# Four transposes in a block, or one before each three products, in the tile loop of an attention and mixture-of-experts kernel

**Profile.** The page is one execution under the profiler, slowest core; times in us unless marked ns, Lnnn a source line. Parts: engine busy times, 40 slices in busy tenths (PEclk is TensorE's granted clock), DMA queues, the critical chain, the costliest instruction groups (busy, mean ns, idle before and its releaser), DMA issues.

```text
span 1210.4 us, 26080 instructions
## 1 busy us (share of the span) xinstructions
PE 1134.2 (94%) x7573; PEld 1036.3 (86%) x7574; DVE 1006.5 (83%) x2517; ACT 805.2 (67%) x1197; POOL 405.3 (33%) x409
## 2 busy tenths in 40 slices
PE   5989999999999999999999995399999999999994
PEld 3679999999999999999999984288888888888884
DVE  5677899999999999999999976488878888787882
ACT  4778777777777777777777742266666666666661
POOL 3111121212222222222222111355565464555553
PEclk9789999999999999999999997599999999999998
DMA  9242444453535353535353314223543555444430
GB/s 267 30 66 42 73 68 79 63 82 63 83 62 84 61 81 66 84 62 83 61 83 63 51 23 126 88 38 52 149 87 68 155 143 140 99 110 90 94 49 4
DMA packets 64005, 99.00 MB, mean 82 GB/s; under 512 B 11703, under 2 KB 38328, under 8 KB 63906
## 3 DMA queue, kind: packets, MB, share of 16 engines
q0 software_dynamic: 35824, 52.58, 28.1%
q1 hardware_dynamic: 28082, 45.19, 13.3%
HBM read 216.36 MB, written 19.10 MB: 195 GB/s over the span
## 4 chain that ended last, share of the span: by engine, by line
PE 80%; DMA 11%; DVE 3%; issue 3%; ACT 1%; POOL 0%; POOLq 0%; DVEq 0%; ACTq 0%
PE bank L1185 15%; PE bank L1443 13%; PE bank L1289 10%; PE bank L1290 10%; PE bank L1288 10%; DMA out<-ysc,cidx 9%; PE bank L1457 8%; PE bank L1314 8%; PE bank L1319 4%; PE bank L1218 2%; PE bank L1340 1%; PE bank L1206 1%; DMA lists<-expert_lists,list_row 0%; DMA expert_lists<-tok,posi 0%; PE bank L1247 0%
## 5 line engine op out<-in xcount | busy, mean ns | idle before, releaser
L1288 PE MATMUL bank<-V,pc 128*128 128x258 f32 x1024 | 310.0, 303 | 0.0
L1289 PE MATMUL bank<-V,pc 128*128 128x258 f32 x1024 | 290.8, 284 | 0.0
L1290 PE MATMUL bank<-V,pc 128*128 128x258 f32 x1024 | 288.3, 282 | 0.0
L1443 PE MATMUL bank<-wup,xT 128*128 128x512 f32 x948 | 241.1, 403 | 0.9 <-DVE xT L1093 0.9
L522 ACT ACTIVATE pc<-bank 128x512 fp32r<-128x512 f32 x256 | 152.5, 596 | 118.5 <-PE bank L1185 113.6
L1443 PEld LDWEIGHTS bank<-wup,xT 128*128 128x128 f32 x948 | 174.6, 191 | 36.3 <-DVE xT L1093 1.3
L496 POOL DMA_INDIRECT out<-ysc,cidx x79 | 141.9, 1797 | 176.9 <-DMA out<-ysc,cidx 94.3
L856 DVE TENSOR_TENSOR pc<-bank,pc 128x512 fp32r<-128x512 f32 x256 | 175.8, 687 | 25.1 <-ACT pc L522 22.7
L1290 PEld LDWEIGHTS bank<-V,pc 128*128 128x128 f32 x1024 | 195.0, 190 | 0.0
L1289 PEld LDWEIGHTS bank<-V,pc 128*128 128x128 f32 x1024 | 194.9, 190 | 0.0
L1288 PEld LDWEIGHTS bank<-V,pc 128*128 128x128 f32 x1024 | 193.1, 189 | 0.1
(11 more groups left out here) (162 smaller groups left out, 1627.8 us busy)
## 6 DMA issues: line engine op xcount, KB each, us to landing
wexp<-in_L_ffn_w SPq DMA_DIRECT2D x243, 512.0 KB, 9.4
adjb<-in_adj POOLq DMA_DIRECT2D x128, 256.0 KB, 4.9
token_rows<-xrow SPq DMA_DIRECT2D x32, 130.0 KB, 5.9
E<-in_x SPq DMA_DIRECT2D x8, 512.0 KB, 9.0
xin<-in_x SPq DMA_DIRECT2D x32, 128.0 KB, 5.5
out<-xin SPq DMA_DIRECT2D x32, 128.0 KB
xg<-token_rows,gidx POOLq DMA_INDIRECT x79, 3.4
out<-ysc,cidx POOLq DMA_INDIRECT x79, 3.9
```

Of the source, the lines that this page charges most:

```text
L1288: mm(acc[:, 0:VW], hi, V[:, j, 0, :], start=j == 0, stop=False)
L1289: mm(acc[:, 0:VW], hi, V[:, j, 1, :], start=False, stop=False)
L1290: ins = mm(acc[:, 0:VW], lo, V[:, j, 0, :], start=False, stop=j == T - 1)
L1443: ins = mm(acc[:, 0:HID], xT[:, r % WR, a, k * P:(k + 1) * P], wup[:, r % 2, n, b, k * HID:(k + 1) * HID], start=(k, a, b) == terms[0], st ...
```

**Timings so far.**

| | before |
|---|---|
| time, median of 3 (lowest, highest) | 1208.19 us (1207.62, 1208.3) |
| the profiled execution: time, span | 1212.17 us, 1210.4 us |
| PE busy | 1134.2 us (94%) |
| PEld busy | 1036.3 us (86%) |
| DVE busy | 1006.5 us (83%) |
| ACT busy | 805.2 us (67%) |
| POOL busy | 405.3 us (33%) |
| L1288, L1289, L1290, the products of the tile loop, 1024 each | 310.0, 290.8, 288.3 us busy |
| L1185, the transposes of `E`, 1024 | 156.7 us busy |

**Computes.**

```python
e = leaky_relu(src + dst.T, 0.2)              # 4096 x 4096
att = softmax(where(adj > 0, e, -9e15), axis=1)
h_prime = att @ Wh                            # 4096 x 256
gi = h_prime @ w_ih.T + b_ih
gh = h @ w_hh.T + b_hh                        # h is layernorm(x)
...                                           # r, z, n of a GRU cell
x = x + (1.0 - z) * n + z * h
x = x + ffn(layernorm(x))                     # top 2 of 16 experts
```

**Change tried.** From the third tile to the last but one, the four transposes of a chunk no longer stand together in front of the twelve products; one stands in front of each three. The waits of both stand ahead of the whole block. The first two tiles and the last keep the order of before, and each engine executes the same instructions.

```diff
                 for b in range(JB):
-                    j = c * JB + b
-                    ins = tr(pT[C % 3][:, b * P:(b + 1) * P], E[:, i % 2, j * P:(j + 1) * P])
-                ins.then_inc(s_tr, 1)
-
-            def accumulate(i, c):
+                    transpose_block(C, b)
+
+            def transpose_block(C, b):
+                i, j = C // CPT, C % CPT * JB + b
+                ins = tr(pT[C % 3][:, b * P:(b + 1) * P], E[:, i % 2, j * P:(j + 1) * P])
+                if b == JB - 1:
+                    ins.then_inc(s_tr, 1)
+
+            def accumulate(i, c, ahead=None):
...
+                if ahead is not None:
+                    i2, c2 = ahead // CPT, ahead % CPT
+                    if c2 % 2 == 0:
+                        pe.wait_ge(s_ex, i2 * Q + c2 // 2 + 1)
+                    pe.wait_ge(s_plo, ahead - 2)
                 for b in range(JB):
+                    if ahead is not None:
+                        transpose_block(ahead, b)
                     j = c * JB + b
...
-                    if live(i, 0):
+                    if live(i, 0) and i < 2:
                         transpose_weights(i * CPT + c + 2)
                         accumulate(i, c)
+                    elif live(i, 0):
+                        accumulate(i, c, i * CPT + c + 2)
```

**Outcome.** New time over old: 1.0196, so slower.

| | before | changed |
|---|---|---|
| time, median of 4 (lowest, highest) | 1207.9 us (1207.28, 1208.3) | 1231.19 us (1225.02, 1233.21) |
| profiled execution: time, span | 1212.17, 1210.4 us | 1233.21, 1231.4 us |

The ratio is 1.0196, 95% interval 1.0156 to 1.0237: slower by 23 us, and the forecast of 1215 us was too low. The page after has as many instructions on each engine as the page before, and more idle time. Columns are: engine and share; for groups, line, engine, instruction, count | busy us, mean ns | idle before, releaser.

The account below looks back on a forecast made before the run. TensorE (busy 100.00 of 100 us) and VectorE (94.12) were both followed; a wait of 1.08 - 0.94 = 0.14 plus 0.1, about 0.24 us a tile, over 29 tiles 7 us, gave 1215 us, range 1207.5 to 1224.

Parts of the forecast that it names:

- TensorE's work stays, alternating adds 0: Steady tiles: four transposes stay 0.44 us, twelve products 1.44 us; no price seen for switching between them, so 0 added.
- The chunk is whole 1.08 us later, and the fifth chunk has no slack ahead of ScalarE: Chunk copied at 412.97, right behind its transposes' end at 412.93: ScalarE and VectorE fall 1.08 us behind TensorE.
- The slack ahead of the GRU was 0.94 us: GRU products wait for hT's low half: ended 419.07, GRU began 420.01, slack 0.94, leaving 0.14 us of wait.
- estimated 0.1: Ahead of the GRU: 0.1 us a tile added for the signal and the first weight load no longer hidden.
- the wait for hT is the only one: Only the GRU's wait for hT was priced: 0.14 plus 0.1, about 0.24 us a tile, 7 us over 29 tiles.
- The direction: Whole kernel: slower by 0.6%; chances slower 0.68, same 0.22, faster 0.1.
- the way to the other side: Alternating overlaps a hidden switching price, 0.005 us at each of 1,920 further switches, wait absorbed: 1199 us; faster given 0.1.

**Why the prediction was wrong.**

**The main cause.** The forecast was 1215 us, a loss of 0.24 us a tile; measured were 1231.19 us and 0.75 us a tile. The change finishes each chunk's transposes behind nine of the twelve products. ScalarE, which copies the transposed chunk, and VectorE, which subtracts behind it, fall behind TensorE by that, and a loop that had half a microsecond of slack now sets the period of a tile: the routing rank product, the last transpose in the fifth block of products (the "fifth chunk's"), ScalarE's copy, VectorE's subtraction and everything behind it in its order up to the routing mask `both`, and the next rank product, which needs the mask. From the rank product to the start of that subtraction was 413.60 - 412.24 = 1.36 us and became 2.48 (the changed kernel's rank product at 402.67, its subtraction at 405.15). From there to the finished mask VectorE took 18.48 us before (393.20, the subtraction one tile earlier, to 411.68) and 18.59 after (405.15 to 423.74). With 0.05 for the signal, the distance from the finished mask to the rank product at 423.79, the loop grew from 19.89 to 21.12 us. VectorE in the timeline before:

```profile
393.20 0.69 DVE L856 TENSOR_TENSOR pc<-bank,pc 128x512 fp32r<-128x512 f32 x1 [0.36 <-ACT pc L522]
```

A tile took 20.41; it takes 21.16, and over 29 tiles that is 22 of the 23 us. Two kernels tell the lateness from the alternation: with the four transposes together but as late, a tile took 21.17 us and the whole 1229.57; with four separate transposes a chunk but early, one in front of each of the first four products, 20.54 us and 1207.22.

**TensorE's work stays, alternating adds 0: nearly.** The prediction saw no price for switching between transposes and products. With the separate transposes early, a tile was 0.13 us longer than before, 24 more switches to a transpose and back. The starts of weight loads show it: a product's load is followed by a transpose's 0.13 to 0.14 us later where another product's follows after 0.12, and a transpose's is followed after 0.10 to 0.11. In the measured result this hides inside the loop, as the four transposes together but late took as long.

**The chunk is whole 1.08 us later, and the fifth chunk has no slack ahead of ScalarE: right.** The distance above, from the rank product to the subtraction, grew by 1.12 us. With only that chunk alternating, a tile took 21.02 us, 0.61 of the 0.75 us lost, at a whole time of 1224.1.

**The slack ahead of the GRU was 0.94 us: this step failed in its size.** The GRU products stand at the head of the next tile and wait for hT, which VectorE finishes behind the chunks. I took hT's end, 419.07, from the timeline, but the GRU's start, 420.01, from the chain, where a matmul's piece begins at the modelled end of the one before. The timeline of the weight loads in the kernel before gives the true start:

```profile
419.61 0.19 PEld L1290 LDWEIGHTS bank<-V,pc 128*128 128x128 f32 x1
419.73 0.78 PEld L1314 LDWEIGHTS bank<-wT,hT 128*128 128x128 f32 x4
```

The slack was 419.73 - 419.07 = 0.66 us, so the wait 1.08 - 0.66 = 0.42, not the 0.14 of the prediction with its estimated 0.1 on top. The changed kernel shows just that: 0.55 us from the last product's load to the GRU's, in place of 0.12.

```profile
410.14 0.19 PEld L1301 LDWEIGHTS bank<-V,pc 128*128 128x128 f32 x1
410.69 0.53 PEld L1325 LDWEIGHTS bank<-wT,hT 128*128 128x128 f32 x3 [0.36 <-DVE hT L884]
```

Counted from the rank product the small terms come out too: hT was finished 1.14 us later than before (7.97 for 6.83), TensorE's last product load came 0.10 later (7.47 for 7.37), and the GRU's load began 0.05 behind hT's end (410.64 to 410.69), so 1.14 - 0.10 - 0.66 + 0.05 = 0.43. The 0.05 is what stands in place of the estimated 0.1.

The Trainium skill states in "Perfetto Trace Analysis", section "Tensor Engine Instruction (MATMUL, LD_WEIGHTS)", that the reported start is the begin of the data's prefetch while the end is estimated from the instruction's size. The trace agrees: the last product ahead of the GRU has a row from 419.73 to 420.01, while the GRU's first product, on the same engine, already has its start at 419.84. The chain's 420.01 is the modelled end of that last product.

**That the wait for hT is the only one: this step failed, too, and it is the larger miss.** The prediction priced the wait for hT alone, 0.24 us a tile. I followed VectorE from the fifth chunk only to hT and stopped there. It works on in order to the mask, which in the kernel before was finished at 411.68 while the rank product's weight load began at 412.14. VectorE and TensorE in the timeline before:

```profile
411.51 0.17 DVE L936 TENSOR_TENSOR both<-pick 128x16 bf16<-128x16 bf16 x1
...
412.14 0.10 PEld L1349 LDWEIGHTS bank<-both,onesb 128*128 128x128 bf16 x1
```

This slack of 0.46 us is smaller than hT's 0.66, so it decides: 1.08 - 0.46 = 0.62 us a tile, which is what the kernel with only the fifth chunk alternating lost (0.61). The two shortfalls, 0.42 ahead of the GRU and 0.62 ahead of the rank product, do not add: the time that TensorE waits for hT is time by which it reaches the rank product later, and only the remainder is waited for there. With hT's subtraction moved ahead alone, the wait for hT vanished, the one for the mask grew from 5.6 to 14.0 us between 200 and 700 us, as much as both together had been (14.2), and a tile still took 21.08 us. With the rank products alone moved behind the next block, the wait for hT was left: 20.95 us, which is within 0.01 the 20.54 of the early separate transposes plus the 0.42 above. With both moved it was 20.52 us and the whole 1212.6. The rest of the changed kernel's tile, from 21.02 to 21.16, comes with the other chunks: 0.10 of it is the third chunk's subtraction, later by that as its copy waits for its own late transposes; no run separates the other 0.04.

**The direction** was right, and the way to the other side, that alternating overlaps a hidden price of 0.005 us at each of 1,920 switches, did not occur. Four separate transposes a chunk are 24 more switches a tile, 696 over 29 tiles, and the early separate transposes show them to cost about 0.005 us each, not to save it; no row gives the 1,920. With the mask's slack in place of hT's the same sum would have been 0.62 us times 29 tiles, 18 us, or 1226; the 0.75 us measured give 22 us, or 1230.

**What to carry to other kernels.**

When a change makes a result later, find the consumer with the least slack by following the producing engine in its own order all the way round the loop to the point where it started, over tile borders, not only to the first consumer that looks tight; the lateness less that smallest slack gives the loss, not the sum of the shortfalls at all consumers. Here it gave 0.62 us a tile where one chunk was late and 0.61 was measured, and taking away either wait alone brought back 0.08 or 0.21 us a tile, both together 0.64. Where a producer is moved behind other work, the place of its last piece counts: four transposes spread over the first four products cost nothing beyond 0.13 us a tile, the same four over twelve cost 0.75. Measure slack ahead of TensorE to the start of its weight load in the timeline, not to a time from the chain.

**What the runs showed of the hardware.**

A wait of TensorE shows smaller in its products' rows than in those of its weight loads. Where the GRU waited for hT, the products' rows in the changed kernel put down 3.8 us over 23 waits between 200 and 700 us, 0.17 each; the loads' rows show 8.6 us, 0.37 each, and the distance of loads grew by 0.43. The wait for the mask, 0.24 in the loads' rows, shows in no product row of the steady tiles; where hT's subtraction was moved ahead it was 0.58 in the loads' rows and 0.35 in the products' (14.0 and 8.4 us over 24 waits). Each row counts from the end of the row before it on its engine. Ahead of the GRU the last product's load ended at 410.33 and the last product, by its modelled end, at 410.54; to 410.69 that is 0.36 and 0.15 us.

The Trainium skill says in "TensorE: Matmul & The Clock Gate", section "Architectural detail: the array is 16× 32×32, not 1× 128×128", that TensorE can draw a weight load ahead of matmuls in flight. The trace agrees for the steady stretch of the kernel before, where the GRU's first load began at 419.73, 0.11 us ahead of its product, while the row of the product before the GRU ran from 419.73 to a modelled end at 420.01.

A transpose of 128x128 between products takes 0.11 us of TensorE's time and costs about 0.005 us more when it stands alone than in a row of four (0.13 us over 24 further switches a tile), at a granted clock of 1.00.
